# Fused attention and mixture of experts: the diagonal mask as matmuls, parts of the norm and the ranks on GpSimd

## The edit

The E items on the diagonal get their mask on TensorE, as four small bf16 matmuls that add a large negative number to the scores before the exponential; GpSimd's mask of the exponentials and the wait for it are gone. In batches 0 to 2 GpSimd does the norm's subtraction, the scaling of the variance, the final product and the copy of the result, then the rank; it also makes the copy of the next batch's tokens. The choice is two steps shorter, since it works on the exponentials without dividing by their sum. Output projection and logits are made and read in halves of four token tiles. Keys are projected, split and stored ahead of the queries. The expert tiles have 16 input and 8 output buffers instead of 8 and 4, and loads are issued 10 tiles ahead instead of 6.

```diff
-LN_STEPS, CHOICE_STEPS, RANK_STEPS, SPLIT_STEPS, TABLE_STEPS = 6, 24, 16, 3, 25
+LN_STEPS, CHOICE_STEPS, RANK_STEPS, SPLIT_STEPS, TABLE_STEPS = 7, 22, 16, 3, 25
-LOADS_AHEAD = 6
+LOADS_AHEAD = 10
...
-    return {0: p(0), 1: p(1), 2: p(2), 4: split(0, 0), 5: p(3), 6: split(0, 1) + split(0, 2), 7: p(4),
-            8: [("SQ", 1, 0, 0)] + split(1, 0), 10: split(1, 1) + split(1, 2), 11: p(5),
-            12: [("SQ", 1, 0, 1), ("SK", 1, 0, 0)]}
+    return {0: p(0), 1: p(3), 2: p(4), 3: split(1, 0), 5: split(1, 1) + split(1, 2) + p(1), 6: p(2),
+            7: [("SQ", 1, 0, 1)] + split(0, 0), 9: split(0, 1) + split(0, 2), 10: p(5),
+            11: [("SQ", 1, 0, 0), ("SK", 1, 0, 0)]}
...
-    frame0 = {5: [one("AT")], 7: [one("O")], 8: ln[0:3], 11: ln[3:5], 13: ln[5:6], 15: [one("XT")], 16: [one("LG")],
-              17: choice[0:6], 18: choice[6:12], 19: choice[12:18]}
-    frame1 = merge({0: choice[18:24], 2: [one("CT")], NE - 1: [one("F")]},
-                   {3 + i: rank[4 * i:4 * i + 4] for i in range(4)},
-                   {6 + i: scatter[2 * i:2 * i + 2] for i in range(4)}, {10 + i: [scatter[8 + i]] for i in range(8)})
+    frame0 = {5: [one("AT")], 7: [one("O", 0)], 8: [one("O", 1), one("L", 0), one("L", 1), one("L", 2), one("LS")],
+              13: [one("L", 3), one("L", 4), one("LP"), one("L", 5), one("L", 6)], 18: [one("XT")], 19: [one("LG", 0)]}
+    frame1 = merge({0: [one("LG", 1)], 9: [one("CT")] + rank + scatter, NE - 1: [one("F")]},
+                   {1 + i: choice[3 * i:3 * i + 3] for i in range(8)})
...
-    steps = [("P", 1, 0, m) for m in range(3)] + [("G", 1, 0, i) for i in range(SPLIT_STEPS)] + [("SQ", 1, 0, 0)]
-    steps += [("P", 1, 0, 3), ("P", 1, 0, 4)] + [("G", 1, 1, i) for i in range(SPLIT_STEPS)] + [("SQ", 1, 0, 1)]
+    steps = [("P", 1, 0, m) for m in (0, 3, 4)] + [("G", 1, 1, i) for i in range(SPLIT_STEPS)] + [("SQ", 1, 0, 1)]
+    steps += [("P", 1, 0, 1), ("P", 1, 0, 2)] + [("G", 1, 0, i) for i in range(SPLIT_STEPS)] + [("SQ", 1, 0, 0)]
...
-    chain = {0: [("N", 0, NG - 1, 1)], 2: [one("AT")], 4: [one("O")], 5: [one("L", 0)], 6: [one("L", 1), one("L", 2)],
-             8: [one("L", 3)], 9: [one("L", 4)], 11: [one("L", 5)], 13: [one("XT")], 15: [one("LG")], 23: [one("CT")]}
-    choice = {16 + i: [one("R", m) for m in range(max(0, 4 * i - 2), min(4 * i + 2, CHOICE_STEPS))] for i in range(7)}
+    chain = {0: [("N", 0, NG - 1, 1)], 2: [one("AT")], 4: [one("O", 0)], 5: [one("O", 1)], 6: [one("L", 0), one("L", 1)],
+             7: [one("L", 2), one("LS")], 9: [one("L", 3)], 10: [one("L", 4), one("LP")], 12: [one("L", 5)], 13: [one("L", 6)],
+             14: [one("XT")], 16: [one("LG", 0)], 17: [one("LG", 1)], 23: [one("CT")]}
+    choice = {18 + i: [one("R", m) for m in range(max(0, 5 * i - 2), min(5 * i + 3, CHOICE_STEPS))] for i in range(5)}
...
-        XB, SB = 8, 4
+        XB, SB, YB = 16, 4, 8
...
-        xins = over("xins", [P, XB, DW], stk_at)
+        xins = over("xins", [P, XB, DW], vaug_at)
...
-            if 1 <= m <= 2:
-                dve.wait_ge(dve_chain, 4 * k + m)
+        def layer_norm(eng, v, settled, b, m):
             if m == 0:
-                v.tensor_reduce(stat[:, 0, :], y, AX.X, ALU.add).then_inc(dve_chain, 1)
+                taken(eng, b, steps_with(b), "O", 0, 0, 1)
+                v.tensor_reduce(stat[:, 0, :], res, AX.X, ALU.add).then_inc(norm_chain, 1)
             elif m == 1:
-                v.tensor_scalar(stat[:, 1, :], stat[:, 0, :], 1.0 / D, None, ALU.mult).then_inc(dve_chain, 1)
+                eng.wait_ge(norm_chain, 4 * b + 1)
+                v.tensor_scalar(stat[:, 1, :], stat[:, 0, :], 1.0 / D, 0.0, ALU.mult, ALU.add).then_inc(norm_chain, 1)
             elif m == 2:
-                v.tensor_tensor(y, y, bc(stat[:, 1, :]), ALU.subtract).then_inc(dve_chain, 1)
+                eng.wait_ge(norm_chain, 4 * b + 2)
+                settled()
+                v.tensor_tensor(res, res, bc(stat[:, 1, :]), ALU.subtract).then_inc(norm_chain, 1)
             elif m == 3:
-                dve.wait_ge(ln_sq, k + 1)
-                v.tensor_reduce(stat[:, 2, :], sq, AX.X, ALU.add).then_inc(dve_chain, 1)
+                eng.wait_ge(ln_sq, b + 1)
+                v.tensor_reduce(stat[:, 2, :], sq, AX.X, ALU.add).then_inc(norm_chain, 1)
             elif m == 4:
-                dve.wait_ge(dve_chain, 4 * k + 4)
+                eng.wait_ge(norm_chain, 4 * b + 4)
+                settled()
                 v.tensor_scalar(stat[:, 0, :], stat[:, 2, :], 1.0 / D, EPS, ALU.mult, ALU.add).then_inc(ln_var, 1)
+            elif m == 5:
+                eng.wait_ge(ln_pow, b + 1)
+                eng.wait_ge(x1_free, b + 1)
+                settled()
+                v.tensor_tensor(x1[0][:, :, 0:D], res, bc(stat[:, 3, :]), ALU.mult).then_inc(x1_done, 1)
             else:
-                dve.wait_ge(ln_pow, k + 1)
+                eng.wait_ge(x1_done, b + 1)
+                settled()
+                v.tensor_copy(xall[:, tokens(b), :], x1[0][:, :, 0:D]).then_inc(x1_kept, 1)
...
+        def fold(eng, v, settled, b, m, out_, in_, scratch, op):
+            if isinstance(b, int):
+                return v.tensor_reduce(out_, in_, AX.X, op)
+            four, two = scratch[:, :, 0:4], scratch[:, :, 4:6]
+            v.tensor_tensor(four, in_[:, :, 0:4], in_[:, :, 4:8], op).then_inc(folded, 1)
+            eng.wait_ge(folded, 2 * (FOLDS * b + m) + 1)
+            settled()
+            v.tensor_tensor(two, four[:, :, 0:2], four[:, :, 2:4], op).then_inc(folded, 1)
+            eng.wait_ge(folded, 2 * (FOLDS * b + m) + 2)
+            settled()
+            return v.tensor_tensor(out_, two[:, :, 0], two[:, :, 1], op)
...
+        def rank(eng, v, settled, b, m):
+            cut, ex, g, cand, tmp = (x[:, :, :] for x in rt)
+            if m == 0:
+                taken(eng, b, steps_with(b), "CT", 0, 0, 0)
+            eng.wait_ge(rt_chain, RT * b + CHOICE_STEPS + m)
+            settled()
+            if m < NT:
+                ins = v.tensor_tensor(run[:, m + 1, :], run[:, m, :], before_it[:, 1, m, :], ALU.add)
...
+            elif m in (13, 14):
+                ins = fold(eng, v, settled, b, m - 13, row_f[:, m - 13, :], ex if m == 13 else g, cand, ALU.add)
+            else:
+                ins = v.tensor_copy(xr[:, :, :], row_f[:, :, :])
+            ins.then_inc(rt_chain, 1)
...
-                sp.wait_ge(split_chain, SPLIT_STEPS * (2 * bb + which + 1))
+                sp.wait_ge(split_chain, SPLIT_STEPS * (2 * bb + 2 - which))
...
-                    sp.wait_ge(y_stored[k % SB], 16 * ((k - XB) // SB + 1))
+                    sp.wait_ge(y_stored[(k - XB) % YB], 16 * ((k - XB) // YB + 1))
...
-                if first == 0 and DIAGONAL[PV_LAST[n]]:
-                    pe.wait_ge(masked, sum(DIAGONAL) * u + sum(DIAGONAL[:PV_LAST[n] + 1]))
...
-                                              start=True, stop=True, skip_group_check=True)
+                                              start=col == 0, stop=not DIAGONAL[m], skip_group_check=True)
+                    if DIAGONAL[m]:
+                        pairs = len(heads) // 2
+                        for k in range(2):
+                            queries = slice(TILE_ROWS * k, TILE_ROWS * k + TILE_ROWS)
+                            for a in range(2):
+                                rows = slice(TILE_ROWS * a, TILE_ROWS * a + TILE_ROWS)
+                                on = ps[:, a, 0:pairs * w].rearrange("p (j q) -> p j q", j=pairs)
+                                mm = nc.tensor.matmul(on[:, :, queries], maskb[rows, k, :],
+                                                      pickb[rows, k, queries].unsqueeze(1).to_broadcast([TILE_ROWS, pairs, TILE_ROWS]),
+                                                      start=False, stop=k == 1, skip_group_check=True)
...
-                    for t in range(NT):
+                    if m == 0:
+                        taken(pe, b, steps, "XT", 0, 0, 0)
+                        pe.wait_ge(wr_in, 16)
+                    for t in range(4 * m, 4 * m + 4):
...
-                            late = part == 1 or DIAGONAL[item] and PV_PARTS[group] == 1
+                            late = part == 1
...
-                        nc.vector.tensor_tensor(res, ps[:, :, :].rearrange("p a (c d) -> p (a c) d", d=D),
-                                                xall[:, tokens(b), :], ALU.add).then_inc(left[s], 1)
-                    if kind == "L":
-                        if m == 0:
-                            taken(dve, b, steps, "O", 0, 0, 0)
-                        layer_norm(dve, b, res, sq, m)
-                        if m == LN_STEPS - 1:
-                            dve.wait_ge(x1_free, b + 1)
-                            nc.vector.tensor_tensor(x1[0][:, :, 0:D], res, bc(stat[:, 3, :]), ALU.mult).then_inc(x1_done, 1)
+                        now = slice(NT * b + 4 * m, NT * b + 4 * m + 4) if isinstance(b, int) else bass.ds(b * NT + 4 * m, 4)
```

(132 more changed lines are left out.)

121 lines of the change are left out of this document (28 added, 93 removed).

## The program it belongs to

```python
q, k, v = heads(x @ Wq), heads(x @ Wk), heads(x @ Wv)     # 16 heads, d_k 8
q, k = rope(q), rope(k)
scores = where(causal, q @ k.T / dk ** 0.5, -inf)
x = layernorm(x + (softmax(scores) @ v) @ Wo)             # no weights, eps 1e-5
g = softmax(x @ Wr)                                       # 8 experts
top2_w, top2_idx = top_k(g, 2); top2_w /= sum(top2_w)
ffn = sum(top2_w * expert[top2_idx](x))                   # relu(x @ W1[e]) @ W2[e], inner width 512
x = layernorm(x + ffn)
```

## Baseline

| what | us |
|---|---|
| three executions, median | 953.15 (949.78 to 961.97) |
| the profiled execution, its own time | 947.57 |
| its span, first to last instruction | 945.5 |
| TensorE matmul busy | 752.8 (80%) |
| VectorE busy | 575.9 (61%) |
| ScalarE busy | 431.7 (46%) |
| GpSimd busy | 318.5 (34%) |

### Its profile

How to read it: one execution, slowest core, us unless ns; L and a number is a source line. 1 busy time by engine, 2 the same in 40 slices (tenths; PEclk the granted TensorE clock), 3 DMA queues, 4 the chain that set the end, 5 groups by cost and what they waited for, 6 DMA issues and landing times.

```text
span 945.5 us, 19150 instructions
## 1 busy us (share of the span) xinstructions
PE 752.8 (80%) x6454; PEld 444.4 (47%) x6454; DVE 575.9 (61%) x974; ACT 431.7 (46%) x537; POOL 318.5 (34%) x417
## 2 busy tenths in 40 slices
PE   5059988879878888988878799878998799698770
PEld 3034434434433443444333344434437699698770
DVE  4667775758787375977746477776753245123642
ACT  1003653736535254644433555435686356364430
POOL 7101213312217232121534212227122436655651
PEclk9555999989978798997879879778999899799885
DMA  7780000543001035210001622001201112325322
GB/s 253 211 121 2 2 2 2 165 73 80 1 2 44 6 121 104 53 41 2 30 21 46 172 54 47 1 2 49 90 21 48 40 50 78 97 69 144 92 85 85
DMA packets 50892, 61.60 MB, mean 65 GB/s; under 512 B 7568, under 2 KB 36240, under 8 KB 50800
## 3 DMA queue, kind: packets, MB, share of 16 engines
q1 hardware_dynamic: 46256, 50.99, 21.8%
q0 software_dynamic: 4544, 9.38, 2.8%
HBM read 33.77 MB, written 26.05 MB: 63 GB/s over the span
## 4 chain that ended last, share of the span: by engine, by line
PE 46%; DVE 17%; issue 12%; DMA 6%; POOL 6%; SPq 5%; ACT 5%; ACTq 0%; POOLq 0%; DVEq 0%
PE opsum L670 10%; DVE negm L981 8%; PE slot L742 8%; PE slot L715 6%; PE slot L807 6%; ACT probs L901 3%; PE opsum L822 3%; PE slot L822 3%; DMA k_dram<-parts 3%; SPq L556 2%; PE slot L697 2%; PE slot L726 2%; PE slot L748 2%; POOL wide_rope L523 2%; DMA early<-k_dram 1%
## 5 line engine op out<-in xcount | busy, mean ns | idle before, releaser
L901 ACT ACTIVATE probs<-slot 128x1024 f32<-128x1024 f32 (+1 forms) x320 | 298.6, 939 | 354.6 <-PE slot L742 353.1
L981 DVE TENSOR_REDUCE negm<-slot 128x2 f32<-128x1024 f32 (+2 forms) x320 | 352.2, 1115 | 113.1 <-PE slot L726 73.8
L1343 POOL TENSOR_SCALAR_AFFINE_SELECT probs<-probs 128x256 f32<-128x256 f32 (+1 forms) x192 | 93.0, 486 | 406.9 <-ACT probs L901 406.1
L670 PE MATMUL opsum<-probs,vaug 128*32 128x256 f32 (+3 forms) x2304 | 202.0, 427 | 4.2 <-POOL probs L1343 2.5
L715 PE MATMUL slot<-early,stq 62*128 62x512 f32 (+3 forms) x384 | 81.5, 456 | 45.1 <-issue 23.6
L1378 POOL DMA_INDIRECT y_rows<-xT,xins x78 | 79.1, 1015 | 86.3 <-DVE xT L1061 73.3
L742 PE MATMUL slot<-stq,early 64*128 64x512 f32 (+3 forms) x384 | 85.3, 470 | 27.4 <-DVE negm L981 18.3
L807 PE MATMUL slot<-xinT,parts 128*128 128x128 f32 x624 | 89.8, 291 | 11.4 <-DVE xinT L1049 11.2
L715 PE MATMUL slot<-stk,stq 62*128 62x512 f32 (+3 forms) x384 | 75.7, 423 | 23.0 <-DVE negm L981 15.0
L807 PEld LDWEIGHTS slot<-xinT,parts 128*128 128x128 f32 x624 | 82.4, 206 | 13.4 <-DVE xinT L1049 12.9
L742 PE MATMUL slot<-stq,stk 64*128 64x512 f32 (+3 forms) x384 | 80.1, 442 | 7.6 <-DVE tcos L959 2.6
(11 more groups left out here) (164 smaller groups left out, 722.0 us busy)
## 6 DMA issues: line engine op xcount, KB each, us to landing
k_dram<-parts SPq DMA_DIRECT2D x16, 512.0 KB, 5.9
stq<-q_dram SPq DMA_DIRECT2D x128, 64.0 KB, 3.5
xins<-x_rows SPq DMA_DIRECT2D x78, 65.0 KB, 1.8
q_dram<-parts SPq DMA_DIRECT2D x8, 512.0 KB, 4.4
early<-k_dram SPq DMA_DIRECT2D x16, 256.0 KB, 4.7
stk<-k_dram SPq DMA_DIRECT2D x16, 256.0 KB, 4.0
yk<-y_rows SPq DMA_DIRECT2D x8, 512.0 KB, 4.9
w1s<-in_L_ffn_W_dram SPq DMA_DIRECT2D x1, 2048.0 KB, 8.9
```

The source lines that it names most:

```text
L670: mm = nc.tensor.matmul(opsum[half][32 * h:32 * h + 32, 512 - w + first:512 - w + last], vaug[g][:, j, h, :], probs[k % RING][:, bank, col ...
L901: nc.scalar.activation(probs[m % RING][:, :, 0:wide], slot[s][:, :, 0:wide], ACT.Exp, scale=SCALE).then_inc(left[s], 1)
L981: nc.vector.tensor_reduce(dst, src, AX.X, ALU.max, negate=True).then_inc(left[s], 1)
L1343: nc.gpsimd.affine_select(out=v, in_=v, compare_op=ALU.is_ge, fill=0.0, base=0, pattern=pattern, channel_multiplier=-1).then_inc(masked, 1)
```

## Measured

Change in run time: -5.7%.

| | before | after |
|---|---|---|
| median | 951.64 us (949.78 to 961.97) | 899.14 us (894.81 to 904.17) |
| span of the profiled execution | 945.5 us | 893.0 us |
| granted TensorE clock, mean | 0.863 | 0.901 |
| TensorE busy | 752.8 us | 731.7 us |

The ratio is 0.9429, with a 95% interval from 0.9344 to 0.9514. The forecast, 938 us with a range from 912 to 965, had the direction right and under a third of the size.

What follows compares the result with a forecast made beforehand. The prediction took TensorE to bound the kernel through attention: 953 us less 28 (VectorE waits), 10 (key stacks) and 5 (tiles), plus 30 (masks), gave 940, less 2 for the clock: 938 us, from 912 to 965.

Steps and rivals of the forecast that it cites:

- The order of the projections: Attention, key stacks: keys projected and stored first give back 10 of 15.1 us of TensorE's waits.
- 2 us for a steadier clock: Whole kernel: a steadier TensorE clock takes the sum from 940 to 938 us.
- The tiles: Expert tiles: deeper buffers save some of one 8.5 us wait for a tile, say 5 us.
- The mask: 192 diagonal attention items: four small matmuls each add 0.16 us an item on TensorE, 30 us.
- the removal of the mask from GpSimd: Attention: TensorE waited only 2.5 us for GpSimd's mask, so its removal frees little by itself.
- The norm off VectorE: Batches' norm and choice: some 24 us taken off VectorE, with halved output steps, returns 28 of 39 us of waits.
- the way to a slower kernel: Masks cost 64 us and GpSimd is late for the next projection: 987 us; slower by over 2%: 0.18.

## Looking back

### Why the forecast had the direction and missed the size

- **The main cause of the 52.5 us is that TensorE's stops went, together with slow work behind them.** Two small parts of the change, neither of which takes any work away, gave 39.9 us when they alone were put into the kernel before (912.6 us against 952.5; by the interval 35 to 48): keys projected and stored ahead of queries, and, in the last batch, GpSimd's steps of the norm placed two tiles ahead of the VectorE steps that wait for them. The first took 25.2 us out of the three intervals in which TensorE had waited for the key stacks, the second 11.5 us out of the first 25 tiles. The two profiles compared differ by 30.8 us only: TensorE is idle 16.5 us less, and 14.3 us less busy with the same number of matmuls, since the time at half speed, worked out from the mean clock, fell from 259 to 232 us.
- **The order of the projections: 10 us forecast, 25 measured.** The step that failed was to give back part of the 15.1 us in which TensorE was seen waiting for the key stacks, and no more. The whole wait went, and 10.1 us on top. The dearest of the three stops, 5.1 us long, stands in a stretch of 24 us at a clock of 0.64, which is 1.00 without the stop; the same matmuls take 1.06 instead of 1.93 us there. At the other two the clock was 0.89 and 0.86.
- **The clock: "2 us for a steadier clock".** The mean rose from 0.863 to 0.901, which is 259 us at half speed before and 177 after. The forecast priced waits by their length; the clock was part of the price of those that went. Not every slow stretch stands behind a stop that the change removed, so how much of the 82 us belongs to these is not shown.
- **The tiles: 5 us forecast, 19.9 measured.** The stop of 8.5 us for a tile was seen; its price was half the true one, for deeper buffers alone gave 10.7 us (5 to 17), and the 25 periods around that stop became 11.4 us shorter. The other half was missed: TensorE twice stopped 3.4 to 3.6 us, because VectorE waited 3.7 us for GpSimd's squares and 3.5 us for its power with a tile's copy behind that wait. Moving these steps was in the diff, among halved output steps, and the forecast passed over it.
- **The mask: 30 us slower forecast, 20.5 us faster measured when done alone.** This is the largest error of a single term, 50 us, and the only one in sign. It has two steps, and both failed. The matmuls were priced at 0.16 us an item from the busy time of similar ones; taken out of the kernel after they cost 13 us, 0.07 us an item, though they are busy 49.7 us. And what the removal of the mask from GpSimd frees was put at nothing, since TensorE waited only 2.5 us for it; this took the direct waits for the cost: in the kernel before, the mask left out with all else the same gave 20 us. GpSimd works in order, and the rotary split of the next batch stood behind masks that waited for ScalarE, 14.3 us after the projection instead of 10.0; this place holds 9.1 of the 20 us, the rest isn't explained. These two, 20 less 13, make only 7 of the 20.5 us. What fills the gap is not shown; the PV groups issued an item sooner moved along with the mask, and that order was not run by itself.
- **The norm off VectorE: 28 us back forecast.** TensorE's waits for VectorE's row maxima, which hold up its score slots, fell by 19.6 us in total, from 39.0 to 19.4; not all of it is the norm's, since the mask on TensorE alone brought them to 27.9. With the norm, rank and copies put back on VectorE they were 44.5 us and the kernel took 916.7 us, 17.6 more. The gain was larger and part of it was paid back: the intervals with norm, choice and scatters gained 41.2 us, and those with the projections lost 21.5 to a new wait of 22.3 us, in two of three batches, for a copy that stands on GpSimd behind sixteen scatters. The forecast had named this lateness, but only as the way to a slower kernel, together with dear masks.
- **The parts don't add up.** Order and last norm, mask, and buffers, each alone in the kernel before, gave 39.9 + 20.5 + 10.7 = 71.1 us, and the norm another 17.6 in the kernel after, against 52.5 measured. The 17.6 us already have the new wait in them. Part of the rest is counted twice: the mask alone took 7.9 us out of the same three intervals as the order. The remainder is not placed.
- The rule that held: TensorE was the bound, and what it got back from waits is what counted. The Trainium skill, GPSIMD Engine Reference, section 4.1, advises VectorE for elementwise work, GpSimd being about twice as slow for two inputs. This trace agrees in part, 1.90 us against 1.23 for the norm's subtraction, 1.5 times; here the slower engine was still the better place, since VectorE held the score slots. What decided was what stands behind a step in its engine's row.
- Not separated: the PV groups issued an item sooner, the halved output steps and the two steps less in the choice.

### What to carry to other kernels

Price a wait of TensorE by its length and by the slower matmuls behind it: read the granted clock of the 20 us after each stop, for it differs from stop to stop. Price the removal of work from an in-order engine by what stands behind that work in its row, not by how long others waited for it directly. And look for steps of two engines that hand over twice within one period: two tiles' distance between the step and the one that waits for it took two stops away here.

### What the runs showed of the hardware

- Small bf16 matmuls that add into a bank just written cost far less here than their busy time: 768 of them are busy 49.7 us and cost 13.
- GpSimd's indirect DMA of 128 rows is issued once each 1.26 us (0.96 busy, 0.30 between), so two for each tile of 1.9 us can't be kept up: beside the scatters a finished tile was sent only each 2.5 us; GpSimd's power of 128x8 numbers took 1.68 us, nearly as long as a product of 128x1024 (1.90).
- At the end of a stop of 3.56 us (737.6 to 741.1 us) the granted clock went from 1.00 to 0.50 for some 3 us, and the next tile's matmuls took 2.08 us instead of 1.06. When stops of 5.7, 4.3 and 5.1 us went, the intervals that held them fell by 2.3, 2.3 and 5.5 us more than that.
